# An edge loop's opening reordered: zeroing of the sums on another engine, and the first two quads ahead of the mixer's opening

**Profiler page.** How to read it: one execution, slowest core, us unless ns; L and a number is a source line. 1 busy time by engine, 2 the same in 40 slices (tenths; PEclk the granted TensorE clock), 3 DMA queues, 4 the chain that set the end, 5 groups by cost and what they waited for, 6 DMA issues and landing times.

```text
span 1251.3 us, 19368 instructions
## 1 busy us (share of the span) xinstructions
PE 1116.9 (89%) x5742; PEld 695.2 (56%) x5742; DVE 881.9 (70%) x2552; ACT 604.1 (48%) x1480; POOL 651.8 (52%) x592
## 2 busy tenths in 40 slices
PE   5999968988999998989898989898979559999996
PEld 3777744554555554545454545454545436666664
DVE  4877747787887888887878887878787504545444
ACT  2454326565665656565656565656565322222220
POOL 2434456576657567676757676767674102222222
PEclk9999978999999999999999999999998769999998
DMA  9674356776777767676767676767675312243420
GB/s 269 216 248 154 134 174 197 205 229 205 226 204 224 214 191 220 202 219 195 221 186 216 198 213 200 212 200 214 189 219 161 127 38 91 89 106 96 132 71 1
DMA packets 134538, 222.25 MB, mean 178 GB/s; under 512 B 33484, under 2 KB 87140, under 8 KB 134424
## 3 DMA queue, kind: packets, MB, share of 16 engines
q0 software_dynamic: 38960, 112.32, 30.9%
q1 hardware_dynamic: 95464, 108.61, 27.9%
HBM read 191.25 MB, written 33.69 MB: 180 GB/s over the span
## 4 chain that ended last, share of the span: by engine, by line
PE 48%; DVE 22%; issue 6%; ACT 5%; DMA 3%; DVEq 2%; POOL 1%; SPq 0%; POOLq 0%; ACTq 0%
PE bank L2120 9%; PE bank L2130 8%; DVE arena L1438 8%; PE bank L1188 7%; PE bank L731 7%; PE bank L1204 5%; DVE arena L1444 4%; PE bank L1187 3%; PE bank L1212 2%; PE bank L740 2%; DMA arena<-kv_table,f_idx 2%; ACT f_dkv L1338 2%; DVEq L1428 1%; POOL arena L1150 1%; PE bank L1196 1%
## 5 line engine op out<-in xcount | busy, mean ns | idle before, releaser
L1150 POOL DMA_INDIRECT arena<-kv_table,f_idx x416 | 499.9, 1202 | 254.6 <-issue 112.0
L1338 ACT ACTIVATE f_dkv<-bank 128x512 f32<-128x512 f32 x416 | 224.7, 593 | 113.2 <-PE bank L1188 113.0
L1438 DVE TENSOR_TENSOR arena<-arena,f_dkv 128x2048 f32<-128x2048 f32 x104 | 237.3, 2282 | 19.1 <-DMA arena<-kv_table,f_idx 17.9
L1188 PE MATMUL bank<-w_side,f_attr 64*128 64x512 f32 x832 | 217.4, 598 | 0.0
L1204 PE MATMUL bank<-arena,f_give 128*64 128x256 f32 x832 | 117.5, 403 | 46.6 <-DVE f_agg_turned L1432 45.3
L1444 DVE CUSTOM_DVE_ANT_0 arena<-bank,arena 128x256 f32<-128x256 f32 x416 | 151.6, 421 | 3.6
L2050 POOL DMA_INDIRECT out_rows<-x_ans,x_target x32 | 49.9, 1561 | 194.0 <-DVEq L2086 194.0
L2130 PE MATMUL bank<-arena,x_mid 128*128 128x256 f32 (+2 forms) x528 | 113.0, 373 | 0.0
L1330 ACT ACTIVATE f_give<-f_give,f_gate 128x64 f32<-128x64 f32 x416 | 110.0, 346 | 0.2 <-DVE f_gate L1424 0.2
L2120 PE MATMUL bank<-x_cols,arena 128*128 128x489 f32 x256 | 108.5, 583 | 0.7 <-ACT x_cols L2093 0.7
L1204 PEld LDWEIGHTS bank<-arena,f_give 128*64 128x64 f32 x832 | 57.3, 140 | 87.9 <-issue 73.4
(11 more groups left out here) (231 smaller groups left out, 1732.4 us busy)
## 6 DMA issues: line engine op xcount, KB each, us to landing
f_row<-in_dst_row SPq DMA_DIRECT2D x52, 504.0 KB
arena<-in_e_w SPq DMA_DIRECT2D x16, 1024.0 KB, 5.3
f_attr<-in_attr_pair SPq DMA_DIRECT2D x52, 256.0 KB
arena<-kv_table,f_idx POOLq DMA_INDIRECT x416
f_window<-parts_table SPq DMA_DIRECT2D x104, 63.0 KB
kv_table<-n_kv SPq DMA_DIRECT2D x25, 256.0 KB, 2.0
parts_table<-n_parts SPq DMA_DIRECT2D x25, 192.0 KB, 1.9
slots<-n_zeros SPq DMA_DIRECT2D x16, 258.0 KB, 3.6
```

The costliest lines, as they stand in the source:

```text
L1150: g.indirect_dma_start(kv[:, (place % RING) * QUAD + j, :], None, kv_table, bass.IndirectOffsetOnAxis(ap=idx[:, (place // 2) % RING, (plac ...
L1188: nc.tensor.matmul(out_, attr[part, (n // 2) % 2, at:at + P], w[part, :], start=False, stop=True).then_inc(proj_done, 1)
L1338: a.activation(dkv[:, (n % 2) * QUAD + j, :], banks[PROJ_BANKS[j]][:, :], ACT.Silu).then_inc(silu_done, 1)
L1438: d.tensor_tensor(here, here, dkv[:, (n % 2) * QUAD:(n % 2 + 1) * QUAD, :], ALU.mult).then_inc(mul_done, 1)
```

**Starting point.**

| what | value |
|---|---|
| median of 3 runs | 1255.97 us (1251.51 to 1258.99) |
| profiled execution, its own time | 1253.07 us |
| its span in the profile | 1251.3 us |
| PE (matmul) busy | 1116.9 us, 89% |
| DVE (VectorE) busy | 881.9 us, 70% |
| POOL (GpSimd) busy | 651.8 us, 52% |
| ACT (ScalarE) busy | 604.1 us, 48% |
| TensorE's mean granted clock | 0.966 |

**Computes.**

```python
x = x + gnn(xn, edge_index, edge_weight, edge_attr) + mix(xn)
x = x + ffn(layernorm(x))            # top-1 of 8 experts, capacity 1.25

def gnn(x, ...):
    q, k, v = layernorm(x) @ Wq.T + bq, ... @ Wk.T + bk, ... @ Wv.T + bv
    dk, dv = silu(edge_attr @ Wdk.T + bdk), silu(edge_attr @ Wdv.T + bdv)
    attn = silu(sum(q[dst] * k[src] * dk, axis=1)) * cutoff(edge_weight)
    agg = segment_sum(v[src] * dv * attn[:, None], dst)
    return x + agg @ Wo.T + bo

def mix(x):                          # 8 heads of 32
    Q, K = elu(x @ Wq) + 1, elu(x @ Wk) + 1
    KV = einsum('nshd,nshv->nhdv', K, v)
    Z = 1 / (einsum('nlhd,nhd->nlh', Q, K.sum(1)) + eps)
    msg = layernorm((Q KV Z) @ Wm)
    return x + layernorm(relu(concat([x, msg]) @ W1) @ W2)
```

**Patch.** The sums `agg` are zeroed by two ScalarE activations (a broadcast number times 0.0) in ScalarE's `prepare` instead of one GpSimd memset, so GpSimd's first instructions in the loop are the index row and the gathers. On TensorE and ScalarE `prepare` moves from ahead of slot -2 to behind it, and on every engine `opening` moves from ahead of slot -1 to behind it; VectorE keeps the mixer's masked blocks first. VectorE's wait for the index row moves to the first quad that reads it.

```diff
--- before.py
+++ after.py
@@ -1084,11 +1084,12 @@
 
         def rounds(slot, before, after, prepare, opening):
 
-            prepare()
             for i in range(-before, -1):
                 slot(i, 0, i)
+            prepare()
+            slot(-1, 0, -1)
             opening()
-            for i in range(-1, NR * RQ + after):
+            for i in range(NR * RQ + after):
                 r = min(max(i, 0) // RQ, NR - 1)
                 slot(i, r, i - r * RQ)
 
@@ -1167,7 +1168,6 @@
                 gathers(i + RING, (n // 2) % 2, n)
 
             with g.If(g.value_load(v["near_flag"][0:1, 0:1], min_val=0, max_val=1)):
-                g.memset(agg[:, :, :], 0.0).then_inc(zero_made, 1)
                 g.iota(count[:, :], [[1, SIDE]], base=0, channel_multiplier=0,
                        allow_small_or_imprecise_dtypes=True).then_inc(once, 16)
                 rounds(slot, RING, 0, lambda: None, lambda: None)
@@ -1391,6 +1391,8 @@
 
             with a.If(a.value_load(v["near_flag"][0:1, 0:1], min_val=0, max_val=1)):
                 def prepare():
+                    for k in range(KB):
+                        a.activation(agg[:, k, :], pairs.eps[:, 0:1].to_broadcast([P, ROWS]), ACT.Copy, scale=0.0).then_inc(zero_made, 1)
                     pairs.w.heads_scalar(a, banks[5])
                     pairs.den_take(a, 0)
 
@@ -1416,6 +1418,8 @@
             def hots(q, n):
 
                 ready(d, sum_done, q - 1)
+                if q == 0:
+                    d.wait_ge(once, 32)
                 d.tensor_tensor(give[:, n % 2, :, :], count[:, :].unsqueeze(1).to_broadcast([P, QUAD, SIDE]),
                                 rel[:, bass.ds(q * QUAD, QUAD)].unsqueeze(2).to_broadcast([P, QUAD, SIDE]), ALU.is_equal).then_inc(give_parts, 1)
 
@@ -1512,10 +1516,10 @@
                     pairs.z_make(d, 0)
                     pairs.qz_make(d, 0)
                     pairs.statistics(d, 0, 0)
-                    d.wait_ge(once, 32)
-                    d.wait_ge(zero_made, 1)
-
-                rounds(slot, 3, 1, lambda: pairs.w.heads_vector(d), opening)
+                    d.wait_ge(zero_made, KB)
+
+                pairs.w.heads_vector(d)
+                rounds(slot, 3, 1, lambda: None, opening)
 
                 n = NR - 2
                 route.choose(d, NR - 4)
```

**Effect.** Run time stayed within half a per cent, up by 0.38%.

The changed kernel takes 1258.89 us (median of 20 runs, 1256.2 to 1263.36); the kernel before, in the same comparison, 1254.59 us. The ratio is 1.0038, with a 95% interval of 1.0025 to 1.0051: some 4.3 us slower, less than half a per cent. The profiled execution took 1261.59 us.

What follows compares the result with a forecast made beforehand. The loop was taken as bound by TensorE from 201.63 us; copy 7.5 us later, then 12.0 us instead of 15.8 to slot 0, made it 3.6 us later, rounded to 3 us net loss: 1259 us, range 1250 to 1266.

Steps and rivals of the forecast that it cites:

- a loss of 3 us: Whole kernel: slot 0 3.6 us later, rounded to a net loss of 3 us as TensorE's clock may go either way.
- a later start reaches the end nearly whole: Start of the loop, a relay between engines ahead of 201.63 us: a shift there should reach the end nearly whole.
- the zeroing on ScalarE holds back the copy of the mixer's weights by 7.5 us: ScalarE, opening: the copy comes only after the zeroing, ending at about 181.1 us against 173.66 before, 7.5 us later.
- quad 0's scoring, 4.6 us, hides: Way to slot 0: quad 0's scoring, 4.6 us from 184.87 to 189.47 before, now hides behind the zeroing.
- Silus until 173.5 us, then the zeroing: ScalarE, opening: quad 0's loads moved by about 169 us, Silu until about 173.5, and then the zeroing.
- Zeroing of 7.0 us: ScalarE: 2 x 3328 columns at about 1.05 ns per column, an estimated 7.0 us, ending at 180.5.
- The remaining way to slot 0 of 12.0 us: From the weights' copy to VectorE's reciprocal at slot 0: 15.8 us before, 12.0 us left, slot 0 at about 193.
- which way TensorE's clock would go: TensorE's clock in the opening may go either way; given as the reason for rounding the net loss to 3 us.
- Gathers 2 us earlier: Opening: gathers start some 2 us earlier, but the chain doesn't wait for them there.
- Masks of half a microsecond without the memset: VectorE's four tiny masks: 5.36 us beside GpSimd's memset, about half a microsecond without it.
- the strongest case for a gain: Zeroing overlaps ScalarE's waits, freed masks and early scoring come through: 7 us won, 1249 us; faster by over 0.5% 0.13.

**Why the prediction came out right, and where its reasons did not.**

The forecast was 1259 us, a small loss by a later start of the edge loop; 1258.89 was measured. That the loss comes by a later start held. That the number fits to 0.1 us is in part luck: the forecast was a loss of 3 us on a base of 1255.97 (three runs), measured were 4.3 us on 1254.59 (twenty runs), and the delay of the start that it came from was 6.0 us and not 3.6.

The main cause of the loss is the place of the mixer's opening, a relay between TensorE, ScalarE and VectorE, which now stands behind quad 0's scores on VectorE and so behind the gathers that the scores wait for. With the zeroing in idle time on ScalarE and that move alone the kernel took 1260.39 us beside 1255.14 of before (ratio 1.0047, 1.0029 to 1.0065); with the same zeroing and no move 1252.75 beside 1254.73 (0.9982, 0.9959 to 1.0006), and with the same zeroing and only the preparation of the weights moved 1254.81 beside 1255.14 (1.0001, 0.9986 to 1.0016). The loss of the late opening is partly waiting and partly TensorE's clock: in its profile slot 0 of the loop (VectorE's second reciprocal of z) came 4.66 us later than before, of which an estimate of 3.6 us is the lower of TensorE's two levels (three groups of matmuls in the relay took 7.98 us, against 4.35 in the same groups at the full clock).

- **That a later start reaches the end nearly whole: held.** Zeroing twice in the same place delayed slot 0 by 5.6 us and the end by 5.9. The 6.0 us of the changed kernel became 4.3, which the last point takes up.
- **That the zeroing on ScalarE holds back the copy of the mixer's weights by 7.5 us, and that this is the price: the step that failed.** The trace has the delay as described: the copy ended at 182.35 us instead of 173.66, 8.7 later. But with the zeroing moved into ScalarE's idle time ahead, the copy started at 177 us, slot 0 came only 2.8 us earlier, and the kernel still took 1258.03 us (ratio 1.0040, 1.0020 to 1.0059, beside 1.0038 with the whole change). With the new order and GpSimd's old memset, so nothing on ScalarE, it took 1258.59 us (1.0046). What stood behind the zeroing was nearly as long: in the kernel with the zeroing moved ahead the loads land at 170.3 us, the gathers at 179.0, quad 0's scores and gates end at 183.6, the opening waits for these on VectorE, and slot 0 starts 3.1 us later than before.
- **That quad 0's scoring, 4.6 us, hides and so is won: wrong by what it displaced.** It did hide in the changed kernel. But in the old order the opening ran in part while the gathers travelled: its relay took 8.65 us on VectorE between its first reciprocal and the scores, and for the first 3.5 us of these, until quad 0's gathers (179.27) and Silus (179.74) were done, its scores could not have started. The new order leaves VectorE idle there (8.07 us in the changed kernel, ended by the gathers) and puts the opening behind.
- **Silus until 173.5 us, then the zeroing: it began at 176.01.** The sum took quad 0's loads as there by 169 us, when as many bytes had moved; the last landed at 170.51, and TensorE projected at the lower clock (1.92 us for four matmuls that take 1.03 at the full one).
- **Zeroing of 7.0 us: measured 5.84.** I scaled it by Silus of 512 columns each (1.05 ns per column); at 3328 columns per instruction it took 0.88. An estimate by the Trainium skill, ScalarE: Activation LUTs, section What ACT_TABLE_LOAD costs, which gives 186 ns + 0.833 ns per element for an activation with immediate operands, is 2.96 us for 3328 columns; the trace agrees, with 2.98 us for each of the two.
- **The remaining way to slot 0 of 12.0 us: measured 13.0**, from 182.35 to 195.35. Slot 0 came 6.0 us late and not 3.6. The forecast left open which way TensorE's clock would go; it went down: the denominator and quad 1's projections, 20 matmuls, took 6.4 us at a granted clock of 0.50, and 3.4 us at 1.00 in the kernel with the zeroing moved ahead.
- **Gathers 2 us earlier: did not happen.** The first gather started at 171.44 us and before at 171.47. Its wait counts all three loads of the quad, the index row of 504 KB too; the last of these landed at 170.51, and the memset of before had ended at 170.61. With the zeroing on ScalarE in the old order, where the loads landed at 169.56, the first gather did start earlier, at 170.49.
- **Masks of half a microsecond without the memset: nearly so**, 0.74 us. Beside the memset three of the four, begun within 0.33 us, took 4.88 to 5.14 us and ended just behind it; alone each takes 0.25. The Trainium skill, SBUF — State Buffer, section Who interferes with whom, says that VectorE and GpSimd share a pair of ports which one instruction holds to its end, and that a VectorE tensor_scalar can need it; the times fit that, though no trace shows the ports. With only the zeroing moved to ScalarE, so in the old order, slot 0 came 2.0 us earlier and the kernel took 1252.75 us (ratio 0.9982, 0.9959 to 1.0006). That is also all that came through of the strongest case for a gain, 7 us won by freed masks, a hidden zeroing and an early scoring.
- **Why 6.0 us at slot 0 became some 4 at the end stays open.** By the fifth addition into the sums the changed kernel was only 3.0 us late in its profile; TensorE's clock was higher in it there. From quad 1's sums on TensorE runs densely; the changed kernel started that run at the full clock of 2.4 GHz, while before, and also the kernel with the zeroing moved ahead, started it at the lower level of 1.2 GHz. That last kernel, whose slot 0 was 2.8 us earlier than the changed one's, stood within 0.2 us of it at the fifth addition. Windows of before, of the changed kernel and of the one with the zeroing ahead, first the 9 us ahead of the dense run, then its first 6.8 us (first number after the window's length: TensorE busy; last three: granted clock, DMA share, GB/s):

```profile
192.63:201.63 9.00, 5.49 (x34) 2.43 (x33) 8.46 (x29) 7.56 (x18) 3.57 (x4) 0.95 0.58 167
201.63:208.43 6.80, 6.80 (x25) 2.92 (x25) 4.51 (x12) 2.26 (x7) 5.50 (x5) 0.56 0.92 243
```

```profile
198.60:207.60 9.00, 5.49 (x35) 2.43 (x33) 8.62 (x29) 7.56 (x18) 4.47 (x4) 1.00 0.23 66
207.60:214.40 6.80, 6.66 (x44) 3.55 (x46) 5.35 (x14) 5.11 (x15) 4.49 (x5) 1.00 0.93 272
```

```profile
195.77:204.77 9.00, 5.49 (x35) 2.43 (x33) 8.62 (x29) 7.56 (x18) 4.48 (x4) 0.94 0.24 64
204.77:211.57 6.80, 6.80 (x26) 2.96 (x26) 4.58 (x12) 2.36 (x8) 3.66 (x5) 0.58 0.86 263
```

TensorE had been busy for the same 5.49 us of the 9 in all three, so why the clock fell in two of them and not in the third is not shown. Nor does the gain last: in the same profiles the changed kernel was 4.8 us later than before at the 15th addition, 6.6 at the 20th and 8.3 at the last. So the zeroing's own share, 2.8 us of slot 0, was given back by the clock for some quads in one execution of each; that this happens in every run, and that it makes the 4.3 us of the medians out of 6.0, is not shown. The medians carry the verdict.

**What to carry to other kernels.**

Before work is moved ahead of a relay between engines, look at what it waits for: work that waits for a transfer belongs behind a relay that can run while the transfer travels, and not in front of it. Look at TensorE's granted clock too: here the late relay ran in part at the lower level, by the estimate above for 3.6 of the 4.66 us by which its end was late. A wait on the chain is not the price of a change as long as a second wait, about as long, stands behind it; take away the first and see which mark ends up last. A start that is earlier on paper (here that of the gathers, freed from a memset) is one only if nothing else holds it, and here a load ended at the same moment.

**What the runs showed of the hardware.**

A memset of 5.64 us on GpSimd made a VectorE instruction of 0.25 us last 5.14 us; with the memset gone from the old order it took 0.25, and with the memset back in the new order 5.15. TensorE's granted clock stood at 0.50 in one kernel and at 1.00 in another for the same sums of quad 1 (1.97 and 1.08 us for eight matmuls), although in the nine microseconds ahead the engine had been busy for 5.49 us in both. A delay of 2.8 us could so vanish within four quads, in one execution of each.
